# Expert tiles taken in pairs with rounded gate and up products, in a fused attention and mixture-of-experts kernel

## The chip, the cores and the metric

The kernel runs on one core of a Trainium2 chip. Time is device microseconds of one execution; the kernel before takes 321.3 us (median of three runs, 319.39 to 323.52). The profiled execution is one more, of 319.46 us.

## What is computed

The input has 8 batches of 512 tokens of 128 numbers. A layernorm is followed by causal attention with 16 heads of 8 numbers and a window of 32 keys, and its output is added to the input. A second layernorm feeds a mixture of experts. The router picks one of 8 choices for each token by the largest logit; the first 7 are experts, the eighth means none. A shared expert runs on every token.

```python
x = x + attention(layernorm(x))                  # 16 heads, 32 keys back
n = layernorm(x)
probs = softmax(n @ w_router)                    # 8 choices, the best one counts
expert(e, t) = (t @ w_up[e]) * silu(t @ w_gate[e]) @ w_down[e]     # 128 -> 512 -> 128
shared(t) = (t @ ws_up) * silu(t @ ws_gate) @ ws_down
x = x + 2 * probs[best] * expert(best, n)        # nothing if best is 7
      + shared(n)
```

## The kernel before, in words

Everything is float32. Work is written out by hand, one instruction list for each engine, and lists meet at semaphores: an engine waits at the head of its list, and what stands behind it waits too. 4096 tokens make 32 tiles of 128.

**Attention** (0 to about 135 us) goes in 16 pairs of tiles, `NP`; a batch has two. For a pair TensorE adds a mask and the scores in `psS` (`scores`, L1296 to L1308), VectorE takes row maxima in two halves (`find_max`, L884), TensorE subtracts them (`shift_scores`, L1320), ScalarE takes exponentials (L724), VectorE transposes them (`turn_probs`, L939), TensorE weighs the values (L1340), VectorE divides and transposes (`output`, L944 to L961), TensorE projects (L1356), ScalarE copies the projection out of PSUM (`evict_proj`, L730), and GpSimd adds it to the residual (`residual`, L494). VectorE then takes statistics of the new rows (`moments_after`, L966) for the second layernorm; GpSimd turns them into mean and deviation (`moments`, `deviations`). In the opening, keys of batch 0 are written by ScalarE (first half, L707) and VectorE (second half, L923), queries by ScalarE (L693).

**Shared feed-forward** (about 135 to 208 us). Here each float32 operand is split into two rounded parts, high and low, in the type float32r: high is a rounded copy, low is what is left. A product is then three matmuls, low x high, high x low and high x high (L1452 to L1454), with 512 columns each. The down product (L1481) is plain float32. Meanwhile VectorE works out a place for each token, so that the tokens of one expert lie together, and GpSimd scatters the rows of `rows` to `sorted_rows` in DRAM (L615 for the last two batches, in halves, and L608).

**Expert tiles** (208 us to the end). `sorted_rows` has MT = 38 tiles of 128 rows, each of one expert (the unused rest are pads); the expert of a tile is known only when the program runs, in `tile_at`. For one tile: SyncE loads the rows (`load`, L351, four transfers; `load_base`, L359, for the gate and the sum so far), VectorE transposes them (`expert_x`, L1145), ScalarE copies gate and up weights of the expert to a fixed place (`take_weights`, L848 and L849), TensorE makes 4 gate products and 4 up products of 128 x 128 x 128 in plain float32 (L1571, L1577), ScalarE takes the SiLU (`expert_silu`, L839), VectorE multiplies (`expert_hidden`, L1210), TensorE makes the down product (`expert_down`, L1590), one tile behind, VectorE scales and adds (`expert_output`, L1220), and GpSimd scatters the result to the output (`write`, L640). `psS` has two halves for gate and up; four PSUM banks take the down products. Outputs run up to three tiles behind, and one behind at the end (`LAG`, `CATCH_UP`). Of the last batch's shared feed-forward, four down products (L1602) stand behind the first tile.

## Time and profile before

| what | value |
|---|---|
| median of three runs | 321.3 us |
| profiled execution | 319.46 us, span 317.7 us |
| attention | to about 135 us |
| shared feed-forward | about 135 to 208.5 us |
| expert tiles | 208.5 to 317.7 us |
| DMA | 32.49 MB, mean 102 GB/s |

The span is what the profiler saw from the first instruction to the last; the execution's time has 1.8 us around it. Matmuls appear as records; a plain float32 matmul has two records, a rounded one has one. Records of TensorE overlap in the timeline, since each includes its way through the array, so the price of one is the distance from start to start. Idle time is put down to what ended last before it.

### The profile page before, as it was taken

The numbers are of one execution on the slowest core, as the hardware profiler recorded it, in microseconds if no ns is written. First come the engines' busy times: TensorE is split into PE (matmuls) and PEld (weight loads), VectorE is DVE, ScalarE is ACT, GpSimd is POOL, SyncE is SP. The second block draws the span as 40 slices with busy tenths as digits, with TensorE's granted clock in tenths as the row PEclk, the third lists the DMA queues.
The fourth block names the chain that finished last, engine by engine and source line by source line (L and its number), as shares of the span: only waits on it lengthen the run. The fifth ranks groups of instructions, "written<-read, shape, count | busy, mean of one in ns | idle before, by whom it ended". The sixth has DMA issues, their size and how long they took to land. (4 is left out here: it accounts for less than half of the span.)

```text
span 317.7 us, 12333 instructions
## 1 busy us (share of the span) xinstructions
PE 302.5 (95%) x4962; PEld 253.0 (80%) x4962; DVE 204.5 (64%) x418; ACT 162.9 (51%) x268; POOL 162.2 (51%) x263
## 2 busy tenths in 40 slices
PE   8899999899789997899999999999999999999995
PEld 8646675665557575587888888899999999999995
DVE  6698998899689896885966434343434444444442
ACT  3434555465345574583643322456666666666650
POOL 7898485923235851840067777362333333324354
PEclk9999999999999999999999999999999999999999
DMA  7961423222232413069812222234233334344340
GB/s 194 348 171 48 123 47 100 60 86 61 84 74 74 117 48 91 2 271 378 235 43 78 102 105 89 74 76 83 61 59 72 74 74 75 71 77 80 73 103 9
DMA packets 53529, 32.49 MB, mean 102 GB/s; under 512 B 26448, under 2 KB 47700, under 8 KB 53474
## 3 DMA queue, kind: packets, MB, share of 16 engines
q1 hardware_dynamic: 48992, 23.18, 29.9%
q0 software_dynamic: 2880, 6.43, 5.7%
q10 hardware_dynamic: 1602, 2.10, 2.1%
q8 instruction: 40, 0.66, 0.9%
q14 instruction: 15, 0.12, 0.1%
HBM read 13.72 MB, written 11.95 MB: 81 GB/s over the span
## 5 line engine op out<-in xcount | busy, mean ns | idle before, releaser
L640 POOL DMA_INDIRECT out<-y,xn_base x38 | 37.4, 983 | 62.1 <-DVE y L1220 60.9
L1210 DVE TENSOR_TENSOR Pr<-psS,PT 128x512 f32<-128x512 f32 x38 | 26.3, 692 | 40.0 <-PE psS L1577 39.6
L724 ACT ACTIVATE Pr<-psS 128x1024 f32<-128x1024 f32 x32 | 32.8, 1026 | 30.8 <-PE psS L1320 30.8
L1571 PE MATMUL psS<-xT,taken 128*128 128x128 f32 x304 | 40.2, 275 | 0.0
L1577 PE MATMUL psS<-xT,taken 128*128 128x128 f32 x304 | 40.1, 275 | 0.0
L884 DVE TENSOR_REDUCE row_max<-psS 128x16 fp32r<-128x1024 f32 x32 | 37.7, 1218 | 3.4 <-PE psS L1308 3.3
L806 ACT ACTIVATE PT<-psS 128x512 f32<-128x512 f32 x32 | 19.1, 598 | 39.0 <-PE psS L1454 28.4
L1035 DVE TENSOR_TENSOR hT<-psS,PT 128x512 f32<-128x512 f32 x32 | 22.3, 697 | 25.8 <-PE psO L1481 17.4
L939 DVE STREAM_TRANSPOSE PT<-Pr 128x1024 f32<-128x1024 f32 x32 | 37.3, 1204 | 0.0
L1571 PEld LDWEIGHTS psS<-xT,taken 128*128 128x128 f32 x304 | 37.1, 192 | 0.1
L1577 PEld LDWEIGHTS psS<-xT,taken 128*128 128x128 f32 x304 | 37.0, 192 | 0.0
L839 ACT ACTIVATE PT<-psS 128x512 f32<-128x512 f32 x38 | 22.7, 598 | 26.8 <-PE psS L1571 26.8
L494 POOL TENSOR_TENSOR rows<-rows,proj 128x256 f32<-128x256 f32 x15 | 10.9, 726 | 44.6 <-ACT proj L730 43.9
L615 POOL DMA_INDIRECT sorted_rows<-rows,half_pos_u x16 | 15.7, 978 | 29.2 <-DVE pos_u L1129 19.8
L848 ACT COPY taken<-gate_sb 128x512 f32 x38 | 23.5, 619 | 13.3 <-PE psS L1577 12.6
L608 POOL DMA_INDIRECT sorted_rows<-rows,pos_u x24 | 24.1, 1005 | 7.7 <-issue 7.0
L1481 PEld LDWEIGHTS psO<-down_sb,hT 128*128 128x128 f32 x224 | 26.1, 192 | 1.4 <-issue 0.8
L1481 PE MATMUL psO<-down_sb,hT 128*128 128x128 f32 x224 | 26.4, 275 | 0.0
L1308 PE MATMUL psS<-Kx,Qx 32*32 32x256 f32 x1024 | 25.0, 384 | 0.0
L1320 PE MATMUL psS<-row_max,minus_ident 128*128 128x512 f32 x64 | 22.4, 431 | 1.5 <-DVE row_max L884 1.4
L849 ACT COPY taken<-up_sb 128x512 f32 x38 | 23.3, 613 | 0.0
L1145 DVE STREAM_TRANSPOSE xT<-xs 128x128 f32<-128x128 f32 x38 | 11.7, 309 | 14.8 <-DMA xs<-sorted_rows 14.6
(203 smaller groups left out, 587.6 us busy)
## 6 DMA issues: line engine op xcount, KB each, us to landing
sorted_rows<-pad_rows SPq DMA_DIRECT2D x9, 528.0 KB, 5.2
xn_base<-sorted_rows SPq DMA_DIRECT2D x38, 66.0 KB, 2.0
xs<-sorted_rows SPq DMA_DIRECT2D x152, 16.0 KB
rows<-in_L_attn_x SPq DMA_DIRECT2D x8, 256.0 KB, 5.8
VD_even<-V SPq DMA_DIRECT2D x28, 72.0 KB
VD_odd<-V SPq DMA_DIRECT2D x28, 72.0 KB
gate_sb<-in_L_ffn_w_gate ACTq DMA_DIRECT2D x1, 1792.0 KB, 12.3
Kx<-K SPq DMA_DIRECT2D x28, 64.0 KB, 2.3
```

Source lines behind the costliest of these rows:

```text
L608: pool.indirect_dma_start(out=sorted_rows, out_offset=bass.IndirectOffsetOnAxis(pos_u[:, g : g + 1], 0), in_=rows[:, g, :, :].rearrange("p ...
L640: pool.indirect_dma_start(out=out_list, out_offset=bass.IndirectOffsetOnAxis(tok_u[:, r, :], 0), in_=y[:, r, :], in_offset=None, bounds_ch ...
L724: nc.scalar.activation(Pr[:, half, :], psS[:, half, :], ACT.Exp, scale=SCALE).then_inc(exp_done, 1)
L848: nc.scalar.copy(taken[:, r % TAKEN, 0, :], gate_flat[:, bass.ds(starts[0], HID)]).then_inc(w_taken, 1)
L849: nc.scalar.copy(taken[:, r % TAKEN, 1, :], up_flat[:, bass.ds(starts[0], HID)]).then_inc(w_taken, 1)
L884: nc.vector.tensor_reduce(row_max[:, half, :], s, AX.X, ALU.max).then_inc(max_done, 1)
L939: nc.vector.transpose(PT[:, half, :], Pr[:, half, :]).then_inc(pt_done, 1)
L1210: nc.vector.tensor_tensor(hs[:, r % 2, :], psS[:, r % 2, 0:512], sg[:, r % 2, :], ALU.mult).then_inc(eh_done, 1)
L1308: last = mm(psG[j * BLK : (j + 1) * BLK, g, t * HPG * KEYS : (t + 1) * HPG * KEYS], Qx[r, b % 2, at : at + BLK], Kx[r, b % 2, :, at : at + ...
L1481: last = mm(psO[:, 1, k * D : (k + 1) * D], hT[:, c, k * P : (k + 1) * P], down_sb[:, SHARED, c * D : (c + 1) * D], start=(c == 0), stop=( ...
L1571: last = mm(psS[:, r % 2, 512 + c * P : 512 + (c + 1) * P], taken[:, r % TAKEN, 0, c * P : (c + 1) * P], xT[:, r % 2, :], start=True, stop ...
L1577: last = mm(psS[:, r % 2, c * P : (c + 1) * P], taken[:, r % TAKEN, 1, c * P : (c + 1) * P], xT[:, r % 2, :], start=True, stop=True,)
```

## The change

The 38 expert tiles become 16 pairs of tiles (two tiles of one expert, 256 rows) and 6 singles. VectorE's placement fills pairs from the front of `sorted_rows` and puts each expert's odd tile at the back.

For a pair, SyncE loads 256 rows in four transfers, and VectorE transposes them in one instruction. ScalarE copies gate and up weights as one rounded block of 1024 (`high_weights`) and rounds the tokens (`high_tokens`); VectorE makes the low part of the weights (`low_weights`), and of the tokens for the first three pairs; GpSimd makes it for the rest (`low_tokens`), between its writes. TensorE takes gate and up of a pair in two halves of the hidden numbers (`paired_hidden`), each with 12 rounded matmuls of 256 columns; the down product stays plain and runs two steps behind. The singles work as all tiles did, with one copy of the weights instead of two. The four last shared down products stand behind the first two halves, two and two.

In the opening VectorE writes the queries of batch 0 between its key halves; ScalarE begins its keys when the first half of the product is done, and afterwards copies zeros that VectorE filled before. TensorE's masks no longer wait for queries and keys. Mean and variance of batch 1 come from VectorE's aggregation (`bn_aggr`) in place of GpSimd's eight steps. At the end of attention, the statistics of pair 13 stand behind the row maxima of pair 15, and ScalarE's copy of projection 13 stands behind one turned batch. Outputs run three behind up to tile 32 and two behind from there. The last two batches' places are worked out first (`place_late`), and the rest two products later.

```diff
+    PAIR = 2 * P
+    NPAIR = (MT - (NE - 1)) // 2
+    PAIRED = 2 * NPAIR
+    TO_PAIR = 1.5 * 2.0**23 * PAIR
+    BY_DVE = 3
...
+        xT_hi = sb_over("V", "xT_hi", [P, 2, PAIR], f32r)
+        xT_lo = sb_over("V", "xT_lo", [P, 2, PAIR], f32r, skip=2 * PAIR * 4)
...
+            def load_pair(s):
+                if s >= 2:
+                    sp.wait_ge(xT_ready, s - 1)
+                load(xs[:, s % 2, :, :], slice(s * PAIR, (s + 1) * PAIR), pair_in[s % 2])
...
+            for n in range(4):
+                load_pair(n)
             sp.wait_ge(base_scattered, 16 * LATE * TPB)
             for i in range(RING):
                 load_base(i, i, wait=False)
+            load_pair(4)
...
+                if i % 2 == 0 and i // 2 + 3 < NPAIR:
+                    load_pair(i // 2 + 3)
+                elif i % 2 == 0 and i + 6 < PAIRED + RING:
+                    load_single(i + 6)
+                    load_single(i + 7)
+                elif PAIRED <= i < MT - RING:
...
-            normalise(1)
+            second = slice(TPB, 2 * TPB)
+            pool.wait_ge(second_aggregated, TPB)
+            then(pool.tensor_scalar(ln_ve[:, second], second_mv[:, :, 1], 1.0, EPS, ALU.mult, ALU.add))
+            deviations(TPB, 2 * TPB)
+            pool.wait_ge(xt_done, 1)
...
-            pool.wait_ge(pos_ready, 1)
+            pool.wait_ge(half_pos_ready, 1)
             for g in range((B - LATE) * TPB, NT):
                 scatter_half(g, 0, x_scattered)
+            pool.wait_ge(pos_ready, 1)
...
+                pool.wait_ge(xT_hi_ready, s + 1)
+                slot = s % 2
+                pool.tensor_tensor(
+                    xT_lo[:, slot, :], xT[:, slot, :], xT_hi[:, slot, :].bitcast(f32), ALU.subtract
+                ).then_inc(xT_lo_by_pool, 1)
+
             for i in range(MT):
+                s, t = divmod(i, 2)
+                if t == 1 and s + BY_DVE < NPAIR:
+                    low_tokens(s + BY_DVE)
                 write(i, i % RING)
...
             evict_k(0, 0)
-            evict_q(0, 0, first=True)
+            act.wait_ge(zeros_ready, 2)
...
             turned_batch(2)
+            evict_proj(NP - 3)
             turned_batch(3)
...
+            def high_weights(s):
+                w = weights_of(2 * s)
+                if s >= 2:
+                    act.wait_ge(eu_done, 2 * s - 2)
+                nc.scalar.copy(taken_parts[:, s % 2, 0, :, :], w).then_inc(w_hi_ready, 1)
+
+            def high_tokens(s):
+                act.wait_ge(xT_ready, s + 1)
+                if s >= 2:
+                    act.wait_ge(eu_done, 2 * s - 2)
+                nc.scalar.copy(xT_hi[:, s % 2, :], xT[:, s % 2, :]).then_inc(xT_hi_ready, 1)
...
+            for c in range(NC - 1):
                 shared_silu(B - 1, c)
-            for s in range(MT):
-                if s + TAKEN - 1 < MT:
-                    take_weights(s + TAKEN - 1, s + TAKEN - 1)
-                expert_silu(s, s)
+            high_tokens(0)
+            shared_silu(B - 1, NC - 1)
+            high_tokens(1)
+            for k in range(MT):
+                expert_silu(k)
+                if k < PAIRED:
+                    s, t = divmod(k, 2)
+                    if t == 1 and s + 2 < NPAIR:
+                        high_weights(s + 2)
...
+            def second_half_keys(lo, hi):
+                dve.wait_ge(k_done, 1)
+                dve.wait_ge(bk_of_ready, 1)
+                for h in range(lo, hi):
+                    last = nc.vector.tensor_scalar(
+                        Kx[:, 0, h, BLK + T // 2 :], psO[:, 0, 0 : T // 2], head_of[:, h : h + 1], bk_of[:, h : h + 1], ALU.mult, ALU.add
+                    )
+                return last
+
+            second_half_keys(0, HPG // 2)
+            dve.wait_ge(q_done, 1)
+            nc.vector.tensor_scalar(Qx[:, 0, :], psA[:, :], bqk_sb[:, 0:1], None, ALU.add).then_inc(q_ready, 1)
+            second_half_keys(HPG // 2, HPG).then_inc(first_k_ready, 1)
             dve.wait_ge(v_done, 1)
...
-                if 1 < p < NP - 1:
+                if p > 1:
                     moments_after(p - 2)
...
                 else:
-                    input_stats(3, stats1_done)
+                    input_stats(2, stats1_done)
                 turn_probs(p, 0)
                 turn_probs(p, 1)
+                if p == 0:
+                    input_stats(3, stats1_done)
                 if p + 4 < B:
                     input_stats(p + 4, stats1_done)
-                if p >= NP - 2:
+                if p == NP - 1:
...
+            def find_odd_rows(t):
+
+                at, moved = pos3[:, :, t], seen[:, :, t]
+                within = psA[:, 0 : NE * NT].rearrange("p (e g) -> p e g", e=NE)[:, :, t]
+                then(nc.vector.tensor_tensor(at, at, within, ALU.add))
+                then(nc.vector.tensor_tensor(moved, at, over_tiles(paired, t), ALU.is_ge))
+                then(nc.vector.tensor_tensor(moved, moved, over_tiles(to_front, t), ALU.mult))
+
+            def place_tokens(t):
+
+                at, moved = pos3[:, :, t], seen[:, :, t]
+                then(nc.vector.tensor_tensor(at, at, over_tiles(shift, t), ALU.add))
+                then(nc.vector.tensor_tensor(at, at, moved, ALU.subtract))
+                then(nc.vector.tensor_tensor(at, at, chosen[:, t, 0:NE].rearrange("p g e -> p e g"), ALU.mult))
+                then(nc.vector.tensor_reduce(pos[:, t], at.rearrange("p e g -> p g e"), AX.X, ALU.add))
...
+            def turn_tokens(s):
+                dve.wait_ge(pair_in[s % 2], 16 * NJ * (s // 2 + 1))
+                if s >= 2 and s - 2 < BY_DVE:
+                    dve.wait_ge(xT_lo_by_dve, s - 1)
+                elif s >= 2:
+                    dve.wait_ge(xT_lo_by_pool, s - 1 - BY_DVE)
...
+                    xT[:, s % 2, :], xs[:, s % 2, :, :].rearrange("p b d -> p (b d)")
+                ).then_inc(xT_ready, 1)
+
...
+            def low_weights(s):
+                _, starts = nc.values_load_multi_w_load_instructions(
+                    tile_at[0:1, 2 * s : 2 * s + 1], engines=[mybir.EngineType.DVE], min_val=0, max_val=(NE - 1) * HID
+                )
+                dve.wait_ge(w_hi_ready, s + 1)
+                slot = s % 2
+                nc.vector.tensor_tensor(
+                    taken_parts[:, slot, 1, :, :], w_flat[:, :, bass.ds(starts[0], HID)],
+                    taken_parts[:, slot, 0, :, :].bitcast(f32), ALU.subtract,
+                ).then_inc(w_lo_ready, 1)
 
             aggregate(0)
...
+            for k in range(MT):
+                s, t = divmod(k, 2)
+                expert_hidden(k)
+                if k < 2:
+                    last_base(2 * k)
+                    last_base(2 * k + 1)
+                ready = k - LAG if k <= PAIRED else k - 2
+                while made <= ready:
+                    expert_output(made, made)
+                    made += 1
+                if t == 0 and s + 2 < NPAIR:
+                    turn_tokens(s + 2)
+                elif t == 1 and s + 2 < NPAIR:
+                    low_weights(s + 2)
+                    if s + 2 < BY_DVE:
+                        low_tokens(s + 2)
+                if PAIRED <= k + 2 < MT:
+                    turn_single(k + 2)
...
-                if h == 0 and groups.start == 0:
-                    pe.wait_ge(q_ready, b + 1)
-                    if b == 0:
-                        pe.wait_ge(k_ready, 1)
-                        pe.wait_ge(first_k_ready, 1)
-                    else:
-                        pe.wait_ge(k_in, 16 * HPG * b)
...
+                if h == 0 and groups.start == 0:
+                    pe.wait_ge(q_ready, b + 1)
+                    if b == 0:
+                        pe.wait_ge(k_ready, 1)
+                    else:
+                        pe.wait_ge(k_in, 16 * HPG * b)
+                if p == 1:
+                    pe.wait_ge(first_k_ready, 1)
...
+            def paired_hidden(k):
+
+                s, half = divmod(k, 2)
+                slot = s % 2
+                pe.wait_ge(xT_hi_ready, s + 1)
+                if s < BY_DVE:
+                    pe.wait_ge(xT_lo_by_dve, s + 1)
...
+                    pe.wait_ge(xT_lo_by_pool, s + 1 - BY_DVE)
+                pe.wait_ge(w_lo_ready, s + 1)
+                if k >= 2:
+                    pe.wait_ge(eh_done, k - 1)
+                else:
+                    pe.wait_ge(h_done, B * NC - 1 + k)
+                for which, left, done in ((0, 512, eg_done), (1, 0, eu_done)):
+                    for c in range(2):
+                        bank = psS[:, half, left + c * PAIR : left + (c + 1) * PAIR]
+                        w = slice((2 * half + c) * P, (2 * half + c + 1) * P)
+                        hi, lo = taken_parts[:, slot, 0, which, w], taken_parts[:, slot, 1, which, w]
+                        mm(bank, lo, xT_hi[:, slot, :], start=True, stop=False)
+                        mm(bank, hi, xT_lo[:, slot, :], start=False, stop=False)
+                        last = mm(bank, hi, xT_hi[:, slot, :], start=False, stop=True)
+                    last.then_inc(done, 1)
+
...
+            for k in range(2, PAIRED):
+                paired_hidden(k)
+                if k % 2 == 0:
+                    [at] = weights_of(k - 2)
+                expert_down(k - 2, at)
```

How the lists move, at three places. First TensorE in the expert tiles before, from one tile's gate to the down product of the tile ahead (`taken` is the copied weights, `Pr` the hidden numbers):

```order
L1557 TENSOR_LOAD tile_at
L1557 ISA x2
L1571 MATMUL psS<-xT,taken 128x128 x4
L1577 MATMUL psS<-xT,taken 128x128 x4
L1590 ISA
L1590 MATMUL psB<-down_sb,Pr 128x128
```

And in the change, the last of a half pair's four groups of three, and the down product that follows:

```order
L1760 MATMUL psS<-xT_hi,taken_parts 128x256
L1761 MATMUL psS<-xT_lo,taken_parts 128x256
L1762 MATMUL psS<-xT_hi,taken_parts 128x256
L1736 TENSOR_LOAD tile_at
L1736 ISA x2
L1791 ISA
L1791 MATMUL psB<-down_sb,Pr 128x128
```

Gate and up are now four such groups a half, and the expert's number for down is fetched between them and the down product, once a pair.

Second, VectorE in the expert tiles before, one tile (`y` is the output):

```order
L1210 TENSOR_TENSOR Pr<-psS,PT 128x512
L1145 STREAM_TRANSPOSE xT<-xs 128x128
L1220 SCALAR_TENSOR_TENSOR y<-psB,xn_base 128x128
L1210 TENSOR_TENSOR Pr<-psS,PT 128x512
L1145 STREAM_TRANSPOSE xT<-xs 128x128
```

And in the change, one pair:

```order
L1375 TENSOR_TENSOR Pr<-psS,PT 128x512
L1390 SCALAR_TENSOR_TENSOR y<-psO,xn_base 128x128
L1277 STREAM_TRANSPOSE xT<-xs 128x256
L1375 TENSOR_TENSOR Pr<-psS,PT 128x512
L1390 SCALAR_TENSOR_TENSOR y<-psB,xn_base 128x128
L1299 TENSOR_LOAD tile_at
L1299 ISA x2
L1304 ISA
L1304 TENSOR_TENSOR taken_parts<-w_sb,taken_parts 128x1024
L1375 TENSOR_TENSOR Pr<-psS,PT 128x512
```

The low weights stand between two products; the product behind them waits for them, and they wait for ScalarE's rounded copy.

Third, VectorE in the opening of attention before:

```order
L923 TENSOR_SCALAR Kx<-psO,head_of,bk_of 128x256 x4
L929 COPY V<-psO 128x64x8
L932 MEMSET Kx 128x1088
L876 BN_STATS stats<-rows 128x6 x4
L884 TENSOR_REDUCE row_max<-psS 128x16 x2
```

And in the change:

```order
L1013 BN_AGGR second_mv<-stats 128x2 x4
L1015 COPY attn_bias<-psO 128x128
L1021 TENSOR_SCALAR Kx<-psO,head_of,bk_of 128x256 x2
L1028 TENSOR_SCALAR Qx<-psA,bqk_sb 128x512
L1021 TENSOR_SCALAR Kx<-psO,head_of,bk_of 128x256 x2
L1032 COPY V<-psO 128x64x8
L978 TENSOR_REDUCE row_max<-psS 128x16 x2
L970 BN_STATS stats<-rows 128x6 x4
```

The fill is gone, the queries stand between the keys, and statistics of batch 2 moved behind the first row maxima.

## Rows read from the trace of the kernel before

**Rows 1.** The page's first part: each engine's busy time, share of the span, instructions.
```profile
PE 302.5 (95%) x4962; PEld 253.0 (80%) x4962; DVE 204.5 (64%) x418; ACT 162.9 (51%) x268; POOL 162.2 (51%) x263
```

**Rows 2.** Busy time in two stretches (us, busy and count by engine, clock, DMA share, GB/s).
```profile
160.00:190.00 30.00, 30.00 (x180) 26.25 (x179) 16.18 (x30) 9.54 (x17) 22.99 (x24) 1.00 0.23 82
220.00:240.00 20.00, 20.00 (x181) 20.00 (x180) 8.20 (x22) 12.77 (x22) 6.17 (x7) 1.00 0.34 68
```

**Rows 3.** Timeline of TensorE in the expert tiles (start us, us, instruction, count).
```profile
240.68 1.06 PE L1571 MATMUL psS<-xT,taken 128*128 128x128 f32 x8
242.47 1.06 PE L1590 MATMUL psO<-down_sb,Pr 128*128 x8
243.36 1.06 PE L1571 MATMUL psS<-xT,taken 128*128 128x128 f32 x8
```

**Rows 4.** Timeline of TensorE in the shared feed-forward of one batch.
```profile
167.48 0.47 PE L1452 MATMUL psS<-xn2T_hi,gate_lo 128*128 128x512 f32 x1
167.79 0.40 PE L1453 MATMUL psS<-xn2T_lo,gate_hi 128*128 128x512 f32 x1
...
173.18 3.73 PE L1481 MATMUL psO<-down_sb,hT 128*128 128x128 f32 x32
176.67 0.47 PE L1452 MATMUL psS<-xn2T_hi,gate_lo 128*128 128x512 f32 x1
```

**Rows 5.** Timeline of TensorE in attention, plain products of 512 columns.
```profile
48.11 1.02 PE L1269 MATMUL psB<-xnT,wqk_sb 128*128 128x512 f32 x2
48.97 1.02 PE L1258 MATMUL psA<-xnT,wqk_sb 128*128 128x512 f32 x2
```

**Rows 6.** Timeline of weight loads, rounded (L1452) and plain (L1571).
```profile
160.25 0.19 PEld L1452 LDWEIGHTS psS<-xn2T_hi,up_lo 128*128 128x128 f32 x1
...
213.77 0.97 PEld L1571 LDWEIGHTS psS<-xT,taken 128*128 128x128 f32 x8
```

**Rows 7.** Groups by form on VectorE, ScalarE, GpSimd (busy us, mean ns | idle before).
```profile
L1210 DVE TENSOR_TENSOR Pr<-psS,PT 128x512 f32<-128x512 f32 x38 | 26.3, 692 | 40.0 <-PE psS L1577 39.6 <-issue 0.4
L961 DVE STREAM_TRANSPOSE OT<-On 128x256 f32<-128x256 f32 x16 | 7.1, 445 | 0.6
L1220 DVE SCALAR_TENSOR_TENSOR y<-psO,xn_base 128x128 f32<-128x128 f32 x18 | 5.7, 315 | 0.2 <-PE psO L1590 0.2
L1025 DVE TENSOR_TENSOR xn2T_lo<-xn2T,xn2T_hi 128x512 fp32r<-128x512 f32 x7 | 4.8, 683 | 0.4 <-ACT xn2T_hi L758 0.4
...
L724 ACT ACTIVATE Pr<-psS 128x1024 f32<-128x1024 f32 x32 | 32.8, 1026 | 30.8 <-PE psS L1320 30.8
L839 ACT ACTIVATE PT<-psS 128x512 f32<-128x512 f32 x38 | 22.7, 598 | 26.8 <-PE psS L1571 26.8
...
L494 POOL TENSOR_TENSOR rows<-rows,proj 128x256 f32<-128x256 f32 x15 | 10.9, 726 | 44.6 <-ACT proj L730 43.9 <-POOL rstd L462 0.7
```

**Rows 8.** Timeline of SyncE's loads and VectorE's transposes where the experts start.
```profile
203.21 14.06 SPq L351 DMA_DIRECT2D xs<-sorted_rows  x28
...
207.92 0.71 DVE L1145 STREAM_TRANSPOSE xT<-xs 128x128 f32<-128x128 f32 x2
```

**Rows 9.** Timeline of GpSimd's last two writes.
```profile
313.87 0.98 POOL L640 DMA_INDIRECT out<-y,xn_base  x1 [1.69 <-DVE y L1220]
...
315.15 0.98 POOL L640 DMA_INDIRECT out<-y,xn_base  x1 [0.30 <-issue]
```

**Rows 10.** Timeline in the opening of attention: TensorE's first masks, VectorE's second pair.
```profile
15.09 0.39 PE L1296 MATMUL psS<-mask_h,pick_h 32*128 32x512 bf16 x2 [1.10 <-ACT Qx L693]
...
26.28 0.36 DVE L944 RECIPROCAL rden<-psO 128x32 f32<-128x32 f32 x1 [0.74 <-PE psO L1340]
```

**Rows 11.** Timeline of VectorE before the last pair's row maxima.
```profile
126.98 0.49 DVE L966 BATCH_NORM_STATS2 stats<-rows 128x6 f32<-128x128 f32 x2 [1.80 <-POOL rows L494]
```

**Rows 12.** Timeline of GpSimd's scatters.
```profile
196.98 0.96 POOL L608 DMA_INDIRECT sorted_rows<-rows,pos_u  x1 [0.71 <-DVE rows L1040]
```

More of the change, by code:

```diff
@@ L344, in _, with load @@
                 load_down(e)
-            def load(i, r, wait=True):
-                if wait:
-                    sp.wait_ge(xT_ready, i - (RING - 1))
+            def load(to, rows_from, done):
                 for a in range(NJ):
@@ L361, in _ @@
             sp.wait_ge(x_scattered, 16 * NT)
-            for i in range(RING):
-                load(i, i, wait=False)
-            for i in range(RING, 2 * RING - 1):
-                load(i, i % RING)
+            for n in range(4):
+                load_pair(n)
             sp.wait_ge(base_scattered, 16 * LATE * TPB)
@@ L473, in normalise @@
             def normalise(n):
-                pool.wait_ge(norm1_ready, 1 if n == 1 else n // 2 + 1)
+                pool.wait_ge(norm1_ready, n // 2)
                 pool.wait_ge(xt_done, n)
@@ L506, in _ @@
             parts_made = [0]
-            first_norm_of(1, 2)
-            normalise(1)
+            second = slice(TPB, 2 * TPB)
[3 more added lines that the diff above has]
+            pool.wait_ge(xt_done, 1)
+            for k in range(TPB):
+                g = TPB + k
+                last = pool.tensor_scalar(
+                    xn[:, k, :], x_all[:, g, :], second_mv[:, k, 0:1], rstd[:, g : g + 1], ALU.subtract, ALU.mult
+                )
+            last.then_inc(norm_done, 1)
             for k in range(TPB):
@@ L1113, in place_in_choices @@
[L1113 to L1125 removed]
+                first, ones_of = pos3[:, :, 0], ones[:, 0:NE]
@@ new lines, in place_choices @@
+                then(nc.vector.tensor_tensor(count[:, :], seen[:, :, NT - 1], first, ALU.subtract))
+                nc.vector.tensor_scalar(rows_of[:, :], count[:, :], 0.5 * P - 0.5, TO_TILE, ALU.add, ALU.add)
+                then(nc.vector.tensor_scalar(pair_rows[:, :], count[:, :], -0.5, TO_PAIR, ALU.add, ALU.add))
+                then(nc.vector.tensor_scalar(pair_rows[:, :], pair_rows[:, :], -TO_PAIR, None, ALU.add))
+                then(nc.vector.scalar_tensor_tensor(
+                    out=odd_rows[:, :], in0=rows_of[:, :], scalar=-TO_TILE, in1=pair_rows[:, :],
+                    op0=ALU.add, op1=ALU.subtract,
+                ))
@@ new lines, in place_choices @@
+                then(nc.vector.tensor_tensor_scan(pairs_end[:, :], ones_of, pair_rows[:, :], 0.0, ALU.mult, ALU.add))
+                then(nc.vector.tensor_tensor_scan(odd_end[:, :], ones_of, odd_rows[:, :], 0.0, ALU.mult, ALU.add))
+                then(nc.vector.tensor_tensor(paired[:, :], pair_rows[:, :], first, ALU.add))
+                then(nc.vector.scalar_tensor_tensor(
+                    out=to_front[:, :], in0=odd_end[:, :], scalar=float(MT * P), in1=pairs_end[:, :],
+                    op0=ALU.subtract, op1=ALU.add,
+                ))
@@ new lines, in place_choices, with over_tiles @@
+                then(nc.vector.tensor_tensor(shift[:, :], pairs_end[:, :], paired[:, :], ALU.subtract))
+            def over_tiles(a, t):
+                return a[:, :].unsqueeze(2).to_broadcast([P, NE, t.stop - t.start])
+            def find_odd_rows(t):
[4 more added lines that the diff above has]
+                then(nc.vector.tensor_tensor(moved, moved, over_tiles(to_front, t), ALU.mult))
@@ new lines, in single_hidden @@
+            def single_hidden(k):
+                pe.wait_ge(xT_ready, turned(k))
+                pe.wait_ge(w_taken, k - PAIRED + 1)
+                pe.wait_ge(eh_done, k - 1)
+                for which, left, done in ((0, 512, eg_done), (1, 0, eu_done)):
+                    for c in range(NC):
+                        last = mm(
+                            psS[:, k % 2, left + c * P : left + (c + 1) * P],
+                            taken[:, k % PLACES, which, c * P : (c + 1) * P], xT[:, k % 2, 0:P], start=True, stop=True,
+                        )
+                    last.then_inc(done, 1)
@@ L1594, in expert_down, with last_down @@
                 last.then_inc(ey_done, 1)
-            shared_up(B - 1, NC - 1)
-            expert_hidden(0, 0)
-            pe.wait_ge(h_done, B * NC)
-            for k in range(TPB):
+            def last_down(k):
+                pe.wait_ge(h_done, B * NC)
                 pe.wait_ge(base_done, B - 1 + max(k - 1, 0))
```

298 lines of the change are left out of this document (161 added, 137 removed).

## The prediction

> **What bounds the kernel now.** The page's first part comes first: TensorE is busy 95% of the span, no other engine over 64% [rows 1]. A share over the whole program hides stages, so the next view is busy time by stretch. In the shared feed-forward (160 to 190 us) and in the expert tiles (220 to 240) TensorE is busy the whole stretch at a granted clock of 1.00, its upper level of 2.4 GHz, while VectorE has 8.20 of 20 us in the expert tiles, ScalarE 12.77 and GpSimd 6.17 [rows 2]. So an expert tile costs what its matmuls cost, until something else becomes slower than them.
>
> The timeline gives that price. A tile starts at 240.68 and the next at 243.36: 2.68 us for three equal parts (gate, up, down) of 8 records, so 0.893 us a part and 0.1117 us a record [rows 3]. Gate and up together are 1.787 us a tile. In the shared stage the same kind of product is done with rounded parts: after the first of its matmuls the next starts at 167.79, and the 24th ends its slot at 173.18, so 5.39 us for 23, or 0.2343 us for one of 512 columns [rows 4].
>
> **The pairs.** A half pair issues 12 rounded matmuls of 256 columns in place of one tile's 16 records for gate and up; down stays as it is. No row shows a rounded matmul of 256 columns; this is the one price that decides, and it is bounded from both sides. At 2.4 GHz 512 columns are 0.2133 us, so the row of 0.2343 has 0.021 us more. If that is paid once for each matmul, 256 columns cost 0.1067 + 0.021 = 0.1277 us. If it grows with the columns, half the row is 0.1172 us. Which one? The plain 512-column products speak for a price by matmul: two records take 0.86 us (48.11 to 48.97), 0.43 each, which is twice 512 columns with 0.003 us over [rows 5]; long streams as such are not slower, so what the rounded ones pay is not a matter of length. I take 0.1277. A half then costs 12 x 0.1277 = 1.532 us where a tile cost 1.787, so 0.255 us less, 32 times: **-8.2 us**. With 0.1172 it is 1.406, and -12.2. A change of kind costs nothing extra: the first rounded matmul takes 0.31 us (0.08 more), but the 32 plain records before it take 3.49 us, 0.08 less than 32 x 0.1117 [rows 4].
>
> Here a rule can be set against the row. The measured slot of 512 rounded columns is 0.2343 us [rows 4]. The Trainium skill, in "TensorE: Matmul & The Clock Gate", section "Back-to-back issue gap", gives N / 2.4 plus about 2.5 ns for warm matmuls, 216 ns for 512 columns and 109 ns for 256; by it the pairs would save 15.3 us, an estimate from that page. The plain records agree with it (0.43 for two passes), the rounded row doesn't, so the rule is no part of the sum; that the surplus disappears at 256 is a rival below.
>
> **What must hide behind 4.85 us a pair** (2 x (1.532 + 0.893)). VectorE: two products (0.692 each), two outputs (0.315 each), a 256-wide transpose (0.445), and the low weights, 1024 wide, at most twice the 512-wide 0.683 [rows 7]: 3.83 us at most. ScalarE: two SiLU of 0.598, a 1024-wide copy (the 1024-wide exponential takes 1.026), and a narrow rounding under 0.6: below 2.9. GpSimd: two writes at 1.28 us from start to start [rows 9], and a 256-wide subtraction, 0.726 [rows 7]: 3.3. SyncE: 28 loads in 14.06 us are 0.50 each [rows 8]; four a pair instead of eight. All are under 4.85, so what counts is waiting. The weight buffer of a pair is free when the up products of the pair two before end. From there: copy 1.03, low weights 1.37, and VectorE's next product 0.69, which is queued behind them: 3.1 us. TensorE meanwhile has three downs and two halves, 3 x 0.893 + 2 x 1.532 = 5.74 us, before it needs any of this. The low tokens on GpSimd, behind one write: 1.03 + 0.6 + 1.28 + 0.73 = 3.6 us. So cost nothing, with over 2 us of cover. The load of a pair waits for a base row whose buffer a write must have left; it is asked for four halves (9.7 us) ahead of its transpose, where now three tiles (8.0 us) are enough for TensorE.
>
> **Smaller edits.** Opening: TensorE waited 1.10 us for the queries that ScalarE wrote after four key copies [rows 10]; now VectorE writes them between its own, the mask products go ahead of the wait, and the keys of the second half are only waited for by the next pair of tiles. But VectorE itself works nearly without a gap there, and all its removed work (a fill) is replaced by the queries and the aggregations; what it can get back is the 0.74 us that it waited for TensorE at 26.28 [rows 10]. I take -0.5, between 0 and -1.1. GpSimd's shorter moments have nobody waiting on them there. End of attention: VectorE waited 1.80 us for GpSimd's residual before its last row maxima [rows 11]; now the maxima go first, but the statistics behind them reach GpSimd later, and GpSimd's queue (moments, first rounding, deviations, next residual) is what VectorE and TensorE wait for next: 0, between -1.8 and +0.7. Placement: more small VectorE steps ahead of the first scatter, but GpSimd's scatters have 0.71 us of waiting later on that absorb a late start [rows 12]; +0.2, between 0 and +1. Start of the experts: now a transpose, a rounding on ScalarE and a subtraction stand between the load and the first matmul, VectorE and ScalarE meet in turn, and the pair's load is the first four issues after 203.21, 2 us, and it must land before VectorE's next product [rows 8]: +0.3, between 0 and +1.2. End: outputs now run two behind to the last tile instead of one; GpSimd, which needs 1.28 us a write (313.87 to 315.15 [rows 9]), gets three writes in a row instead of two after the last product. The third starts one slot less 0.3 us later: **+1.0**. The six singles and the last four shared downs cost what they did.
>
> **Sum** against the profiled execution, 319.46 us: -8.2 - 0.5 + 0 + 0.2 + 0.3 + 1.0 = -7.2, so 312.3. The median of the runs shown, 321.3, is 1.8 above that execution; taking under half of that for the usual scatter gives **313.0 us**, own range 310.5 to 315.5.
>
> **Rivals.** B, the surplus grows with the columns (0.1172 us): 4.0 us less, 309. For it: only one width is in the trace, and half of it is the plainest reading. Against: rows 5. C, the surplus is gone at 256 columns, and the matmul runs at the pace of a plain record, 0.1117 us, which also streams 256 columns: 12 x 0.1117 = 1.340, saving 14.3, so 307. For it: plain records show that pace with a weight load each. Against: rows 4. By the gap of 109 ns in the Trainium skill's section named above it would be 306, an estimate. D, VectorE's chain sets the pace: rounding, low weights, and products in series; a pair then takes as long as two tiles now (5.36 us) and only the tail's loss is left, 320 to 321. For it: its busy time is 79% of the pair, and it now waits for ScalarE, which waits for TensorE. Against: 2 us of cover above. E, the slower side: the weight load becomes the pace. Its record lasts 0.19 us in the rounded stage, under a slot of 0.234, where it was never seen overlapping the next; under a slot of 0.107 it no longer fits. If rounded loads can't overlap, 12 x 0.19 = 2.28, plus 0.893 is 3.17 us a half, 0.49 x 32 = 15.8 us more, 336. It decides once a slot is over 0.149 us (1.787 / 12). Against: eight plain loads of the same length take 0.97 us, 0.111 from start to start [rows 6].
>
> **Chances.** Forecast 0.54, B 0.24, C 0.08, D 0.09, E 0.05. About 2% is what a measurement of this kernel can tell from no change: 314.9 from a median of 321.3. Four fifths of the forecast's own range lie below that (0.43), with B and C nearly whole: faster 0.74; same 0.20 (the rest of the forecast and D); slower 0.06 (E, and the end of D). The range of 8 in 10 runs from 306 to 317: it takes in A to C and leaves out D, E and the outer edge of C.
>
> **What would show it.** In the changed profile: a slot of the 256-column matmuls near 0.128 us (0.117 is B, 0.112 C, 0.19 E); TensorE without gaps from the first half to the last tile (gaps before the rounded matmuls, ended by VectorE or GpSimd, are D); three writes 1.28 us apart after the last product; the first row maximum about 1 us earlier, but the second pair's under 0.8. The prediction falls if the slot is outside 0.11 to 0.14, or if TensorE waits over 3 us in the pairs.

## The result and the profile after

The changed kernel takes **309.85 us** (median of 10 runs, 308.46 to 312.79), the kernel before 320.25 (10 runs, 318.18 to 323.52): a ratio of 0.969, 95% interval 0.966 to 0.973, so 10.4 us less. Forecast were 313.0, faster, with 306 to 317 as the range. The sign and the range hold; the size is that of the second case, rival B (309).

The profiled execution of the change took 311.62 us, 1.8 over its median, where that of before lay 0.8 under its own. So the two traced executions differ by 7.8 us (their spans by 8.1) where the medians differ by 10.4, and what follows accounts for the traces.

First the page of the change, its part on the engines:

```profile
span 309.6 us, 11890 instructions
PE 292.9 (95%) x4834; PEld 241.9 (78%) x4834; DVE 224.2 (72%) x442; ACT 148.4 (48%) x230; POOL 174.2 (56%) x269
```

And its windows, columns as in [rows 2], in the shared feed-forward and in the pairs:

```profile
160.00:190.00 30.00, 30.00 (x179) 25.97 (x179) 20.04 (x42) 9.90 (x17) 22.38 (x23) 1.00 0.23 82
240.00:260.00 20.00, 20.00 (x176) 20.00 (x176) 14.66 (x27) 11.56 (x19) 11.61 (x14) 1.00 0.47 93
```

TensorE's share is 95% as in [rows 1], but of a span that is 8 us shorter. In the pairs it is still busy all of the time at a granted clock of 1.00, while VectorE has gone from 8.20 us in 20 to 14.66 and GpSimd from 6.17 to 11.61: the work was moved off the one full engine onto two that had room.

Next TensorE's timeline in the pairs, one half from its predecessor's down product to its own (columns as in [rows 3]):

```profile
230.72 1.05 PE L1791 MATMUL psA<-down_sb,Pr 128*128 x8
231.53 0.36 PE L1760 MATMUL psS<-xT_hi,taken_parts 128*128 128x256 f32 x1
231.72 0.28 PE L1761 MATMUL psS<-xT_lo,taken_parts 128*128 128x256 f32 x1
231.84 0.28 PE L1762 MATMUL psS<-xT_hi,taken_parts 128*128 128x256 f32 x1
...
232.90 0.28 PE L1762 MATMUL psS<-xT_hi,taken_parts 128*128 128x256 f32 x1
233.02 1.05 PE L1791 MATMUL psO<-down_sb,Pr 128*128 x8
```

From the second rounded matmul (231.72) to the next down product (233.02) lie 11 slots in 1.30 us, **0.1182 us** each. From down to down it is 2.30 us; over the three halves from 217.21 to 224.13 it is 6.92 / 3 = 2.307 where a tile took 2.68 [rows 3], so 0.373 less. 32 times that is **11.9 us**; the forecast had 8.2. With the slot rival C (0.1117) and rival E (0.19) fall as well: the weight loads of these matmuls still show 0.19 us each, but they start 0.118 us apart, so they overlap.

The span can be cut at two places that both traces have:

| stretch | before | after | difference |
|---|---|---|---|
| start to the first expert product | 208.52 | 209.38 | +0.86 |
| from there to the start of the last down product | 104.66 | 94.69 | -9.97 |
| from there to the end of the span | 4.52 | 5.53 | +1.01 |

The +0.86 of the first stretch is not the same in every execution. In this one the clock fell twice in attention, to 0.50 in the opening (below) and to 0.53 at 86 to 88 us, behind a wait of 1.87 us that no other engine ended. In e6 and e10 below, which have the same attention, the clock stays at 1.00 there, and the first expert product starts at 206.49 and 206.83.

The middle stretch gave less than 11.9 in the main because of one wait, which took 1.71 us. Here are VectorE's and SyncE's rows and TensorE's row at that place, from the timeline (the bracket tells the idle time before the row and what ended it):

```profile
212.56 0.45 SPq L380 DMA_DIRECT2D xs<-sorted_rows  x1
220.15 1.77 SPq L397 DMA_DIRECT2D xn_base<-sorted_rows  x4
221.96 5.58 SPq L380 DMA_DIRECT2D xs<-sorted_rows  x8
...
227.15 0.45 DVE L1277 STREAM_TRANSPOSE xT<-xs 128x256 f32<-128x256 f32 x1 [2.15 <-DMA xs<-sorted_rows]
227.52 0.65 DVE L1375 TENSOR_TENSOR Pr<-psS,PT 128x512 f32<-128x512 f32 x1
...
228.31 1.15 PE L1791 MATMUL psB<-down_sb,Pr 128*128 x8 [1.71 <-DVE Pr L1375]
```

SyncE stood from 213.0 to 220.15 at its wait for the last scattered halves, and behind that wait and four base rows was queued the load of the fifth pair (221.96). VectorE reached that pair's transpose and waited 2.15 us for it; its next product, which a down product needs, stood behind the transpose. TensorE lost 1.71 us.

The end is as forecast, three writes 1.28 us apart on GpSimd where [rows 9] had two:

```profile
304.47 0.97 POOL L693 DMA_INDIRECT out<-y,xn_base  x1 [1.71 <-DVE y L1390]
305.75 0.97 POOL L693 DMA_INDIRECT out<-y,xn_base  x1 [0.30 <-DVE y L1390]
307.02 0.97 POOL L693 DMA_INDIRECT out<-y,xn_base  x1 [0.30 <-issue]
```

In the opening of this execution the first masks start at 13.23 instead of 15.09 [rows 10], a lead of 1.9 us, but the second pair's start at 21.34 where they started at 21.33. The rows of GpSimd and TensorE between them, from the timeline:

```profile
14.49 3.13 POOL L557 TENSOR_SCALAR xn_base<-rows,second_mv,rstd 128x128 f32<-128x128 f32 x4
17.68 1.00 PE L1429 MATMUL psA<-ident,xn_base 128*128 128x128 f32 x4 [0.85 <-POOL xn_base L557]
18.32 1.20 PE L1499 MATMUL psS<-row_max,minus_ident 128*128 128x512 f32 x2
19.35 2.06 PE L1447 MATMUL psB<-xnT,wqk_sb 128*128 128x512 f32 x2
```

And TensorE's windows there (busy and count, granted clock, DMA share, GB/s):

```profile
16.00:18.00 2.00, 1.12 (x12) 0.96 1.09 340
18.00:20.00 2.00, 2.00 (x7) 0.50 1.17 201
20.00:22.00 2.00, 2.00 (x37) 0.69 0.57 96
```

TensorE runs out of work at 16.8 and waits 0.85 us for batch 1's normalised rows, with the second row maxima's product queued behind the transposes of these rows. After that idle time the granted clock falls from 1.00 to 0.50, from the 2.4 GHz level to the 1.2 GHz one, and two products that took 1.12 us before take 2.06. The four normalisations themselves take 3.13 us, where they took 1.76 before the change.

Not every execution of this attention goes so. The traces of e9, e3 and e4 below show the same (first masks at 13.15 to 13.27, a wait of 0.85 to 0.97 us, a clock of 0.50, the second pair's masks at 21.32 to 21.45). In those of e5, e6, e7 and e10 TensorE's first masks start later, at 13.88 to 14.53, GpSimd's rows cost it 0.25 us at most, the clock stays at 1.00, and the second pair's masks start earlier, at 20.11 to 20.77.

### The profile page after: what moved, and what is told of

The parts are those of the page before. It is cut to its first block and busy times, and to the rows that moved or that the text cites. A ratio compares the mean times of both kernels' runs of the same rounds, so it can differ in the third digit from the quotient of the medians.

```text
span 309.6 us, 11890 instructions
## 1 busy us (share of the span) xinstructions
PE 292.9 (95%) x4834; PEld 241.9 (78%) x4834; DVE 224.2 (72%) x442; ACT 148.4 (48%) x230; POOL 174.2 (56%) x269
## 5 line engine op out<-in xcount | busy, mean ns | idle before, releaser
L693 POOL DMA_INDIRECT out<-y,xn_base x38 | 38.6, 1015 | 39.4 <-DVE y L1390 38.2
L1760 PE MATMUL psS<-xT_hi,taken_parts 128*128 128x256 f32 x128 | 38.3, 299 | 0.0
L1762 PE MATMUL psS<-xT_hi,taken_parts 128*128 128x256 f32 x128 | 36.1, 282 | 0.0
L1761 PE MATMUL psS<-xT_lo,taken_parts 128*128 128x256 f32 x128 | 35.9, 280 | 0.0
L667 POOL DMA_INDIRECT sorted_rows<-rows,half_pos_u x16 | 16.5, 1032 | 30.1 <-DVE half_pos_u L1250 20.4
L660 POOL DMA_INDIRECT sorted_rows<-rows,pos_u x24 | 23.1, 961 | 8.7 <-issue 7.0
L1760 PEld LDWEIGHTS psS<-xT_hi,taken_parts 128*128 128x128 f32 x128 | 24.3, 190 | 0.2 <-issue 0.2
L1761 PEld LDWEIGHTS psS<-xT_lo,taken_parts 128*128 128x128 f32 x128 | 24.2, 189 | 0.0
L1762 PEld LDWEIGHTS psS<-xT_hi,taken_parts 128*128 128x128 f32 x128 | 24.0, 188 | 0.0
L1304 DVE TENSOR_TENSOR taken_parts<-w_sb,taken_parts 128x1024 fp32r<-128x1024 f32 x16 | 19.6, 1227 | 5.0 <-ACT taken_parts L920 4.1
```

What stands on the lines that cost most here:

```text
L660: pool.indirect_dma_start(out=sorted_rows, out_offset=bass.IndirectOffsetOnAxis(pos_u[:, g : g + 1], 0), in_=rows[:, g, :, :].rearrange("p ...
L693: pool.indirect_dma_start(out=out_list, out_offset=bass.IndirectOffsetOnAxis(tok_u[:, r, :], 0), in_=y[:, r, :], in_offset=None, bounds_ch ...
L1760: mm(bank, lo, xT_hi[:, slot, :], start=True, stop=False)
L1761: mm(bank, hi, xT_lo[:, slot, :], start=False, stop=False)
L1762: last = mm(bank, hi, xT_hi[:, slot, :], start=False, stop=True)
```

## The experiments

Each is the changed kernel with one edit, or with several where the text says so. Of e1 to e4 the kernel before took 318.65 us on the same chip, beside e5 to e8 318.63; 0.9692 of that, the change, is 308.8.

### e1: the pairs without the edits to attention

```
...
-            second = slice(TPB, 2 * TPB)
-            pool.wait_ge(second_aggregated, TPB)
...
+            first_norm_of(1, 2)
+            normalise(1)
...
-            act.wait_ge(zeros_ready, 2)
-            nc.scalar.copy(Kx[:, 1, HPG // 2 :, :], Kx[:, 1, 0 : HPG // 2, :]).then_inc(zeros_ready, 1)
+            evict_q(0, 0, first=True)
...
```

> The pairs, the singles and the placement stay; the opening, the end of attention and batch 1's moments are put back as they were. Theory: the attention edits gave nothing in the end (the second pair's masks start at 21.33 us before and 21.34 after them, the shared feed-forward at 132.50 and 133.11), so this kernel takes 309 to 310.5 us, like the change, and its shared feed-forward starts at 132.5. Rival: the profiled execution of the change was disturbed by its clock falling to 0.50 twice in attention, and in the others the edits are worth 1 to 2 us; then this takes 311 to 312.

309.1 us, a ratio of 0.973 (0.969 to 0.977), like the change's 0.969 within the intervals. So most of the gain comes without the edits to attention. That these give nothing is not shown: the two ratios differ by 0.004, or 1.3 us, with an uncertainty of 1.7 us, an estimate from the two intervals. That the shared feed-forward starts at 131.34 here, and not at the 132.5 forecast, says how little one execution's start of it means: in the executions of the kernels that share the change's attention it lies between 130.4 and 133.1, as TensorE's waits for no other engine ("issue" in the waits view) and falls of the clock in mid-attention vary.

### e2: the form of GpSimd's normalisation

```
+            then(pool.tensor_scalar(mean[:, second], second_mv[:, :, 0], -1.0, 0.0, ALU.mult, ALU.add))
...
+            then(pool.tensor_tensor(ln_b[:, second], mean[:, second], rstd[:, second], ALU.mult))
...
-                    xn[:, k, :], x_all[:, g, :], second_mv[:, k, 0:1], rstd[:, g : g + 1], ALU.subtract, ALU.mult
+                    xn[:, k, :], x_all[:, g, :], rstd[:, g : g + 1], ln_b[:, g : g + 1], ALU.mult, ALU.add
```

> Only batch 1's normalisation on GpSimd is changed: multiply and add with a made shift in place of subtract and multiply. Theory: the form is what makes each of the four last 0.79 us and not 0.44 as before, so the four end about 1.0 us earlier, TensorE no longer waits 0.85 us for them ahead of the second row maxima's product, the clock does not fall there, and the second pair's masks start near 20.3 instead of 21.34; if VectorE keeps the lead to the end of attention, 0.5 to 1.0 us less, 309. Rival 1: each still takes 0.79 us, because VectorE's work beside it is the cause; then nothing changes, 309.9. Rival 2: they are shorter, but the lead is lost at later waits in attention, 309.9.

GpSimd's rows and TensorE's, from the timeline:

```profile
15.07 1.76 POOL L559 TENSOR_SCALAR xn_base<-rows,rstd,ln_b 128x128 f32<-128x128 f32 x4
17.00 0.60 PE L1431 MATMUL psA<-ident,xn_base 128*128 128x128 f32 x4
...
18.75 1.12 PE L1449 MATMUL psB<-xnT,wqk_sb 128*128 128x512 f32 x2 [0.19 <-ACT xnT L753]
19.81 0.40 PE L1469 MATMUL psS<-mask_h,pick_h 32*128 32x512 bf16 x4
```

The form is the cause of the longer rows: 0.44 us each with multiply and add, 0.79 with subtract and multiply, in every trace taken with either. (The two forms also read their scalars from different tensors; no run separates that from the operations.) In this trace the wait is gone, the clock stays at 1.00, and the second pair's masks start at 19.81, 1.53 earlier than in the change's. How much of that is the form depends on the execution it is set against. In e8 below, which has the new form and its first masks as early as the change's trace (13.19), TensorE does not wait for the rows, the clock stays at 1.00, and the second pair's masks start at 19.43, 1.91 earlier. Against e6, e7 and e10, which have the old form and no fall of the clock (20.11 to 20.40), e2 is ahead by 0.3 to 0.6 us, and at the third pair by nothing: 27.29 against 27.13 to 27.37, where the change has 28.00. So the form matters mainly where TensorE gets there early enough to wait. The time, 308.98 us with a ratio of 0.971 (0.967 to 0.974), shows nothing. Rival 1 falls; between the theory and rival 2 this run does not decide.

### e3: the outputs one behind at the end

```
-                ready = k - LAG if k <= PAIRED else k - 2
+                ready = k - LAG if k <= PAIRED else k - (1 if k >= MT - 3 else 2)
```

> Only the order of VectorE's last outputs: one behind instead of two from the third last tile on. Theory: the third queued write costs 1.0 us, so the time from the last product's start to the end of the span falls from 5.5 us (304.07 to 309.6) to 4.5, and the time to 308.8. Rival: GpSimd catches up no sooner because the earlier writes only move closer together, 309.9.

307.12 us, a ratio of 0.964 (0.961 to 0.968). GpSimd's last writes start at 299.24, 301.92 and 303.19, so two stand behind the last product again, and from that product's start (301.23) to the end of the span (305.8) it is 4.57 us instead of 5.53: 0.96 less, as expected. (The medians differ by 1.7; no row accounts for the rest.)

### e4: the fifth pair's load ahead of the wait

```
-            for n in range(4):
+            for n in range(5):
                 load_pair(n)
             sp.wait_ge(base_scattered, 16 * LATE * TPB)
             for i in range(RING):
                 load_base(i, i, wait=False)
-            load_pair(4)
```

> Only SyncE's order: the fifth pair's tokens are asked for ahead of the wait for the last scattered halves, not behind it and the four base rows. Theory: the 1.71 us that TensorE waited at 228.31 hang on that load, which was queued behind 7.1 us of waiting; without it no wait over 0.3 us is left in the pairs, 308.2. Rival: the wait only moves, to the base rows that the first outputs need or to the sixth pair's load: 309.5 to 309.9.

307.55 us, a ratio of 0.965 (0.961 to 0.970). From 205 us on TensorE has no wait in the list any more, and from its first half (207.63) to the last down product (300.34) it takes 92.71 us, where the three kernels above take 93.98 to 94.20 with waits of 0.9, 1.2 and 1.1 us at that place. The wait is gone and did not move elsewhere, and the three other traces that have the early load (e8, e10, e11) show no wait from 205 us on either. In the eight traces that have the old order (the change, e9, e1 to e3, e5 to e7) it goes from 0.3 to 2.0 us, 1.3 in the mean; the 1.71 of the change's trace lie in the upper half. The rival falls.

### e5: rounded matmuls of other widths

```
...
+                cuts = (0, 384, 512) if b < 4 else (0, 256, 512)
...
+                for f, u in zip(cuts, cuts[1:]):
...
+                    mm(bank[:, f:u], lo, xn2T_hi[:, ti], start=True, stop=False)
...
```

> In the shared feed-forward the rounded products of batches 2 and 3 are cut into 384 and 128 columns, those of batches 4 and 5 into 256 and 256; batches 0, 1, 6 and 7 keep 512. Theory (the surplus grows with the columns, as the pairs' slot of 0.1175 us says): 384 columns take 0.176 us, 256 take 0.117, so batches 4 and 5 last as long as uncut ones. Rival (a surplus of 0.021 us for each matmul, as the prediction had it): 384 take 0.181 and 256 take 0.128, and 24 matmuls of a batch cut in two last 0.5 us longer. For 128 columns: 0.059 or 0.074 us if only the columns count, 0.11 if the weight load sets the pace.

TensorE's timeline, a group of 384 and 128 columns, then the second of batch 5's products of 256 and the down product behind the last of them:

```profile
168.30 0.34 PE L1641 MATMUL psS<-xn2T_lo,up_hi 128*128 128x384 f32 x1
168.47 0.34 PE L1642 MATMUL psS<-xn2T_hi,up_hi 128*128 128x384 f32 x1
168.65 0.22 PE L1640 MATMUL psS<-xn2T_hi,up_lo 128*128 128x128 f32 x1
168.71 0.28 PE L1641 MATMUL psS<-xn2T_lo,up_hi 128*128 128x128 f32 x1
168.82 0.28 PE L1642 MATMUL psS<-xn2T_hi,up_hi 128*128 128x128 f32 x1
168.93 0.39 PE L1640 MATMUL psS<-xn2T_hi,gate_lo 128*128 128x384 f32 x1
...
177.54 0.28 PE L1641 MATMUL psS<-xn2T_lo,gate_hi 128*128 128x256 f32 x1
...
183.09 3.73 PE L1670 MATMUL psO<-down_sb,hT 128*128 128x128 f32 x32
```

One run, 309.99 us. 384 columns take 0.35 / 2 = 0.175 us. From 177.54 to 183.09 lie 47 slots of 256 columns, 0.1181 us each, as in the pairs; two of them are 0.236, beside 0.2343 for 512 uncut [rows 4]. So the surplus over 2.4 GHz grows with the columns (0.011 us at 256, 0.015 at 384, 0.021 at 512): the whole price is 0.456 to 0.461 us per 1000 columns at all three widths, and next to nothing is paid once for each matmul. The theory holds and the forecast's price falls. The 128-column rows show where that ends: the first takes 0.06, the two behind it 0.11, which is the pace of eight weight loads in [rows 6]; here too the loads start 0.11 us apart (167.79, 167.90, 168.01, 168.12). That is rival E's mechanism, at a width that the change does not use.

### e6: more work for VectorE

```
...
+                if s >= 4:
+                    nc.vector.tensor_tensor(
+                        spare[:, s % 2, :], w_flat[:, 0, bass.ds(starts[0], HID)],
+                        taken_parts[:, slot, 0, 0, :].bitcast(f32), ALU.subtract,
+                    )
```

> VectorE gets one more subtraction of 512 elements (0.69 us) ahead of the low weights of pairs 4 to 15; its result is read by nobody. Theory: VectorE works about 3.7 us of a pair's 4.61, so 0.69 us still fits, TensorE has no new waits in the pairs, and the time stays within 1 us of the change's. Rival: VectorE's chain has no cover left, and each pair becomes 0.5 to 0.7 us longer, 6 to 8 us in all.

308.97 us (one run). The window of 20 us in the pairs:

```profile
240.00:260.00 20.00, 20.00 (x176) 20.00 (x175) 19.02 (x32) 10.31 (x17) 12.64 (x14) 1.00 0.43 87
```

VectorE is busy 19.02 of 20 us (in part because the low weights behind the added operation show 2.18 us instead of 1.23 in every second pair), and TensorE still never waits there; its only wait in the pairs is the one of e4's load (2.0 us in this execution). So the pairs had at least 0.69 us of cover, rival D falls; another 0.69 us a pair would be 3 us in these 20, more than is left.

### e7: the last heads ahead of the statistics

```
-                if p == NP - 1:
-                    moments_after(p - 1)
             output(NP - 1)
+            moments_after(NP - 2)
```

> Only the end of attention: VectorE does the last pair's heads ahead of the statistics of the pair before it. Theory: the 2.22 us that VectorE waits at 135.57 for GpSimd's residual no longer stand ahead of the heads, these start about 0.7 us earlier after the first shared gate, and TensorE's wait of 0.46 us before the last projection goes: 0.5 us less. Rival: the statistics, now later, delay the last batch's moments on GpSimd and with them the routing and the scatters, and TensorE waits somewhere in the shared feed-forward: 0 to 1 us more.

TensorE no longer waits 0.46 us before the last projection, and from its first shared gate to the first half it takes 75.68 us (131.48 to 207.16), where the change takes 76.27 and e1 to e4 76.13 to 76.30; e8 and e11 below, which have the same order, take 75.70 and 75.69. So 0.5 to 0.6 us are won at that place and nothing comes of the rival. The time, 309.95 us with a ratio of 0.970 (0.965 to 0.976), is too coarse for it.

This trace shows one thing more. At the place of e4's wait TensorE stands for 1.91 us, and behind it the clock falls (window of three microseconds: busy and count, granted clock, DMA share, GB/s):

```profile
228.00:231.00 3.00, 3.00 (x16) 0.53 0.35 73
```

The change with its 1.71 us and e6 with its 2.00 keep 1.00 over the three microseconds that follow. So a wait of this length is followed by a fall in some executions and not in others.

### e8 to e11: together

> GpSimd's form, the outputs one behind at the end, the earlier load and the order of heads and statistics together. Theory: they lie in four stages that follow each other, so their gains add: 0.7 (second pair's exponentials), 1.0 (tail), 1.2 (wait in the pairs), 0.5 (last projection), 3.4 us under the change, a ratio of about 0.959 to the kernel before where the change has 0.969. Rival: an earlier start of the experts meets the scatters and loads, which don't come earlier, and half of it is lost again: 0.964.

306.52 us, a ratio of 0.962 (0.958 to 0.966): less than the 3.4 us expected. Since its interval still touched the change's, the two and a version with e3 and e4 alone ran side by side on one chip:

> The change itself, unaltered, beside the two next ones on one chip. Theory: 0.969 of the kernel before.

> The change with the outputs one behind at the end and the earlier load, and nothing else. Theory: the tail's 0.95 us and the wait of 0.9 to 2.0 us before one half's down product lie behind one another, so 1.9 to 2.9 us under the change on this chip, a ratio of 0.960 to 0.963. Rival: without them the four edits' gain was all of the opening and the end of attention; then the change's ratio, 0.969.

> All four edits again, beside the change. Theory: GpSimd's form and the order of heads and statistics bring another 0.5 to 1.3 us over the tail and the load: 0.956 to 0.960. Rival: what attention gains is lost in the scatter of its own waits for code and the clock, and this kernel stands with the one that has the tail and the load alone, 0.960 to 0.963.

| kernel | median, us | ratio to before | 95% interval |
|---|---|---|---|
| e9, the change | 309.34 | 0.970 | 0.965 to 0.975 |
| e10, tail and load | 306.74 | 0.963 | 0.957 to 0.969 |
| e11, all four | 305.63 | 0.961 | 0.955 to 0.967 |

Tail and load are worth 2.6 us by the medians, within the 1.9 to 2.9 expected. The other two add 1.1 by the medians, but the intervals of e10 and e11 overlap almost whole, so that these two pay in the time is likely and not shown. (That the waits in attention which no other engine ended are waits for code, as e11's text has it, no view shows.) Against e9 the intervals of the ratios still overlap at their ends, but side by side on that chip each of e11's six executions (304.57 to 307.85) is shorter than each of e9's (308.54 to 311.11), so that the four together pay is shown. What shows the two large gains singly are the rows of e3 and e4.

## Why the prediction came out as it did

**What bounds the kernel** held: in the pairs TensorE is busy at the full clock, and what one half costs is what its matmuls cost.

**The pairs: the step that failed.** The term was -8.2 and measured -11.9. The step that missed is the choice between the two bounds of the 256-column slot, 0.1277 and 0.1172. It is 0.1182, at the lower end, for which the prediction had 0.24. The reason given for the upper end was that plain products of 512 columns show no surplus that grows with length [rows 5]; that compared two kinds of matmul, and says nothing of how the surplus of the rounded kind grows. In e5 it grows with the columns. With one width in the trace, half of its slot was the nearest row, and the better choice. By the formula for an isolated gap in the Trainium skill, "TensorE: Matmul & The Clock Gate", section "Back-to-back issue gap", 256 columns would take 109 ns and 512 columns 216, an estimate from that page. The pairs measure 118 ns and the shared stage 234, so these traces do not agree with it for the rounded kind.

**What must hide** held, but for the load of the fifth pair (next paragraph). VectorE's rows of a pair sum to 3.71 us where 3.83 was the bound (the low weights 1.227, at most 1.37; the transpose 0.43). GpSimd's low tokens took 0.85 on average where 0.726 was taken. e6 shows that cover was left.

**Start of the experts: mis-sized.** Taken was +0.3, at most +1.2; the trace has 1.71, and the mean of eight traces is 1.3. The first half itself started without a wait. The prediction counted the first four issues of SyncE alone, and of later loads it said that each is asked for 9.7 us ahead of its transpose; the fifth pair's was asked for 5.2 us ahead (221.96 to 227.15). What was late was this load, behind a wait on the same queue for something that it does not need: what stands behind a waiting instruction was asked of VectorE and GpSimd, and not of SyncE. The point at which the prediction would fall, 3 us of waits, was not reached.

**End:** +1.0 forecast, +1.01 measured, and e3 takes 0.96 of it away.

**Opening and end of attention:** -0.5 and 0 forecast; what they give together e1 cannot tell from nothing. In the change's trace the first maxima came 1.86 us earlier (14.85 against 16.71) and the second pair's masks not at all; in the executions without a fall of the clock these came 0.6 to 1.2 us earlier. That the second pair gains less than the first is what the prediction said, but where the gain was lost whole it was for another reason: not VectorE's queue but GpSimd's slower form and the clock behind it. "GpSimd's shorter moments have nobody waiting" missed that the normalisation behind them had become longer: 3.13 us instead of 1.76 for the same four tiles. At the end of attention the maxima of the last pair, at 126.23 instead of 127.38, were won, and the last heads, at 135.98 instead of 135.13 and behind a wait of 2.22 us for GpSimd's residual, were lost again: the queue that the text named.

**Placement:** the first scatter is 1.0 us later (160.82 against 159.79), 0.6 of it because the shared feed-forward starts later in this trace (133.11 against 132.50), and a later wait of GpSimd absorbs it (1.64 us at 197.87; 0.71 before [rows 12]), as forecast.

**The figure.** Of the 3.2 us between 313.0 and 309.85, the slot alone explains 3.7; the start of the experts goes the other way by 1.0 (1.3 instead of 0.3) and the opening, taken as nothing, by 0.5. That gives 310.8. No row accounts for the last 0.95 us; they lie within the interval of the ratio, which is about 1.1 us to either side.

## What to carry to other kernels

When a price is known at one size only, scale the row before arguing from another kind of instruction; and where two bounds differ by half of the term, give them nearly equal chances. When work is moved off a full engine, list what every queue has to do in the first microseconds of the new stage: here a load that stood behind somebody else's wait cost TensorE 1.3 us in the mean, and the moved work no wait that the traces show. An opening that starts earlier gains only what its next wait allows, and an idle stretch of TensorE can cost twice, once as the wait and once as a lower clock after it. One trace of each kernel is not enough to read a stage from: the same attention lost its lead in four traces and kept part of it in four others.

## What the runs showed of the hardware

GpSimd's two-scalar operation on 128x128 f32 takes 0.44 us as multiply and add and 0.79 us as subtract and multiply, in the forms that e2 sets side by side. Rounded matmuls take 0.2343 us for 512 columns, 0.175 for 384 and 0.118 for 256, and at 128 columns 0.11, the pace of the weight loads. And the clock: in the four traces in which TensorE waited 0.85 us or more for batch 1's rows (the change, e9, e3, e4) it fell to 0.84 over 13 to 24 us, and in e6 and e7, where the wait was 0.19 and 0.25, and in e5 and e10, which show none, it stayed at 1.00. In the pairs a wait of 1.91 us was followed by 0.53 (e7), and waits of 1.71 and 2.00 by 1.00 (the change, e6).
